# One compare instruction for the eight one-hots of a group, in the passes without weights

### Which function is being tuned?

```python
def spmm(edge_row, edge_col, edge_val, dense):          # layer 0, twice, over src, with edge_weight
    return segment_sum(edge_val[:, None] * dense[edge_col], edge_row)
...
for l in range(3):                                      # layer 1, three times, over dst, unweighted
    agg = segment_sum(h[src], dst) * inv_deg
    h = h @ W_self[l] + agg @ W_neigh[l] + bias[l]
    if l < 2:
        h = relu(h)
...
w = dinv_sqrt[row] * dinv_sqrt[col]                     # layer 2, once, over src
h = segment_sum(w[:, None] * x[col], row)
h = h @ W + b
...
msg = einsum('nf,rfo->rno', h, weight)[rel_type, src] * norm * gate   # layer 3, over dst, weighted
agg = relu(segment_sum(msg, dst))
```

### What was edited?

In the passes without weights, `hot` makes the eight one-hots of a group by a single compare of `iota` (read again for each of the eight) with eight key columns (each read for 128 elements). It signals once for a group, and so does `hot` in the passes with weights, where the eight instructions stay. TensorE waits for the group's signal.

```diff
                 def hot(g, k, used):
                     dve.wait_ge(half_sums, 2 * used)
+                    if weight is None:
+                        nc.vector.tensor_tensor(
+                            onehot[:, GROUP * k:GROUP * (k + 1), :],
+                            iota[:, :].rearrange("p (o e) -> p o e", o=1).to_broadcast([P, GROUP, P]),
+                            key[:, ds(GROUP * g, GROUP)].rearrange("p (j o) -> p j o", o=1).to_broadcast(
+                                [P, GROUP, P]), ALU.is_equal).then_inc(hots, 1)
+                        return
                     for j in range(GROUP):
-                        o, s = onehot[:, GROUP * k + j, :], GROUP * g + j
-                        if weight is None:
-                            ins = nc.vector.tensor_scalar(o, iota[:, :], key[:, ds(s, 1)], None, ALU.is_equal)
-                        else:
-                            ins = nc.vector.tensor_scalar(o, iota[:, :], key[:, ds(s, 1)], weight[:, ds(s, 1)],
-                                                          ALU.is_equal, ALU.mult)
-                        ins.then_inc(hots, 1)
+                        s = GROUP * g + j
+                        ins = nc.vector.tensor_scalar(onehot[:, GROUP * k + j, :], iota[:, :], key[:, ds(s, 1)],
+                                                      weight[:, ds(s, 1)], ALU.is_equal, ALU.mult)
+                    ins.then_inc(hots, 1)
...
                         for h in range(2):
-                            pe.wait_ge(hots, l * STEPS + GROUP * g + HALF * (h + 1))
+                            pe.wait_ge(hots, l * GROUPS + g + 1)
                             pe.wait_ge(added, l * STEPS + GROUP * g + HALF * (h + 1))
```

### What does the profiler show before the change?

How to read it: one execution, slowest core, us unless ns; L and a number is a source line. 1 busy time by engine, 2 the same in 40 slices (tenths; PEclk the granted TensorE clock), 3 DMA queues, 4 the chain that set the end, 5 groups by cost and what they waited for, 6 DMA issues and landing times. The chain is left out here.

```text
span 11977.8 us, 119376 instructions
## 1 busy us (share of the span) xinstructions
PE 5743.3 (48%) x25508; PEld 4051.3 (34%) x25508; DVE 5417.6 (45%) x15109; ACT 1113.3 (9%) x3281; POOL 6683.9 (56%) x7017
## 2 busy tenths in 40 slices
PE   5230034443444544445454544443444499984444
PEld 4220023332333433334343433332333344443333
DVE  6940044444444634444444444445444433334445
ACT  0020000000000300002000110001000033320000
POOL 2777766665666466664666556664666500016665
PEclk7565567776777867778777777776677799997767
DMA  1131023333333333222333223333333322223333
GB/s 42 15 78 10 2 81 89 88 89 99 87 89 87 110 91 87 85 86 78 87 88 87 77 86 87 87 88 95 88 89 88 99 90 92 92 93 88 89 88 98
DMA packets 516728, 978.78 MB, mean 82 GB/s; under 512 B 140114, under 2 KB 325849, under 8 KB 516450
## 3 DMA queue, kind: packets, MB, share of 16 engines
q0 software_dynamic: 306496, 769.08, 23.1%
q1 hardware_dynamic: 195286, 191.16, 4.9%
q10 hardware_dynamic: 14852, 17.47, 0.5%
HBM read 811.17 MB, written 173.07 MB: 82 GB/s over the span
## 5 line engine op out<-in xcount | busy, mean ns | idle before, releaser
L803 POOL DMA_INDIRECT ring<-table,stage x4992 | 4734.1, 948 | 2791.2 <-issue 1510.1
L1383 PE MATMUL ps_sum<-ring,onehot 128*128 128x256 f32 x11648 | 3758.8, 486 | 4959.6 <-DVE acc L1131 3119.1
L1383 PEld LDWEIGHTS ps_sum<-ring,onehot 128*128 128x128 f32 x11648 | 2790.6, 249 | 5891.5 <-issue 5316.6
L1131 DVE TENSOR_TENSOR acc<-acc,ps_sum 128x256 f32 x4992 | 2097.8, 420 | 2673.2 <-issue 1408.8
L777 POOL DMA_INDIRECT by_srcD<-ring,stage x800 | 975.0, 1219 | 274.1 <-issue 228.4
L803 POOL DMA_INDIRECT ring<-rel_table,stage x832 | 788.9, 948 | 498.0 <-ACT stage L628 253.2
L815 POOL COPY acc<-zeros 128x256 f32 (+1 forms) x245 | 122.6, 500 | 1471.2 <-ACT nh L691 1044.9
L1339 PE MATMUL ps_sum<-ring,nhT 128*128 128x512 bf16 x3920 | 943.2, 379 | 0.6
L1117 DVE TENSOR_SCALAR onehot<-iota,early 128x128 f32<-128x128 f32 x1664 | 489.0, 360 | 359.1 <-issue 337.8
L1339 PE MATMUL ps_M<-W,nhT 128*128 128x256 bf16 x4116 | 550.1, 287 | 134.1 <-DVE nt L1086 72.1
L1115 DVE TENSOR_SCALAR onehot<-iota,D_key 128x128 f32<-128x128 f32 x2496 | 544.7, 298 | 145.1 <-issue 135.5
(11 more groups left out here) (174 smaller groups left out, 3692.1 us busy)
## 6 DMA issues: line engine op xcount, KB each, us to landing
rel_table<-onehot SPq DMA_DIRECT2D x392, 256.0 KB, 2.1
ring<-table,stage POOLq DMA_INDIRECT x4992
table<-nt SPq DMA_DIRECT2D x245, 128.0 KB, 1.7
ring<-rel_table,stage POOLq DMA_INDIRECT x832
by_srcD<-ring,stage POOLq DMA_INDIRECT x800
nx<-in_x_dram SPq DMA_DIRECT2D x96, 128.0 KB, 2.0
splitD<-ring SPq DMA_DIRECT2D x24, 384.0 KB, 2.9
table<-acc SPq DMA_DIRECT2D x1, 6272.0 KB, 20.3
```

The source lines that it names most:

```text
L803: nc.gpsimd.indirect_dma_start(out=ring[:, slot, :], out_offset=None, in_=table, in_offset=bass.IndirectOffsetOnAxis(ap=stage[:, slot:slot ...
L1131: nc.vector.tensor_tensor(a, a, ps_sum[:, j:j + 1, :], ALU.add).then_inc(added, 1)
L1383: ins = nc.tensor.matmul(ps_sum[:, j, :], onehot[:, GROUP * (k % 2) + j, :], ring[:, GROUP * k + j, :], start=True, stop=True)
```

### How fast was the old version?

| what | value |
|---|---|
| median time | 10527.59 us |
| profiled execution, its span | 11977.8 us |
| GpSimd busy | 6683.9 us (56%) |
| TensorE matmul busy | 5743.3 us (48%) |
| VectorE busy | 5417.6 us (45%) |
| ScalarE busy | 1113.3 us (9%) |
| one-hots without weights (line 1115) | 3328 instructions, 744.4 us busy in all |
| adds into the accumulator (line 1131) | 4992 + 832 instructions, 420 ns each |
| first and last gather start | 1540.6 and 11933.2 us |

### Did it help?

Change in run time: +1.3%.

The changed kernel takes 10672.82 us (median of four, 10659.66 to 10675.92) against 10530.14 us for the kernel before, measured beside it (10516.74 to 10533.79): ratio 1.0134, 95% interval 1.0122 to 1.0146. It is slower by 142.7 us. That is 0.34 us for each of the 416 groups without weights.

What follows compares the result with a forecast made beforehand. The prediction took GpSimd to set the pace in the four passes without weights, VectorE's saving being off the path. To the timed 10527.59 us it added 70 us of interference: 10600 us, range 10380 to 10760.

Steps and rivals of the forecast that it cites:

- GpSimd paces the passes without weights: Four passes without weights: a group of eight gathers costs GpSimd about 10 us, VectorE 5.7 us, so GpSimd sets the pace.
- the profiled waits for staged indices (1472.8 us): GpSimd's profiled waits behind TensorE and VectorE: nearly gone unprofiled, as 11977.8 us less them is almost the timed 10527.59.
- the way to a faster kernel: If 840 us of staging waits are partly real, a fifth back less 50 us gives about 10410 us; faster: chance 0.30.
- the compare is shorter than the eight one-hots but off the path: VectorE, 416 groups: 1212 ns against at most 2384 ns, gaining up to 1.2 us each, about 490 us, off the path.
- The size of the interference: Compare slowing GpSimd's gathers: taken as 0.17 us per group, 70 us, from possible 50 to 250 us.
- The waiting out: GpSimd sits out what is left of a compare it meets, about half of 1212 ns: 0.6 us per group, 250 us.
- the spread rate: Scatters beside back-to-back compares took 1301 against 1177 ns; spread over time, 0.12 us per group, 50 us.

### Why the prediction named the cause and mis-sized it

The main cause of the slowdown: VectorE's long compare has both operands in SBUF, and a gather that starts while it runs waits until it ends. The changed kernel took 142.7 us more, and its gathers held GpSimd 162.6 us longer. With iota in PSUM in pass 5 and nothing else changed, the longest gather of that pass fell from 1997 to 976 ns and the pass from 1078.7 to 1039.4 us. With the eight short one-hots back and the single signal kept, the kernel took 10511.2 us, against 10512.2 us for the kernel before.

- That GpSimd paces the passes without weights: right. The kernel before was profiled a second time, with a span of 10505.8 us; there such a pass takes 1042.4 to 1043.3 us, which is 832 gathers of 1.25 us each. Within the changed kernel's pass 5 GpSimd waits for nothing but its own issue.
- That the profiled waits for staged indices (1472.8 us) are hardly there in a timed run: right, from the arithmetic 11977.8 - 1472.8 = 10505 us. The second profiled execution had just that span, and 83.5 us of such waits. So the way to a faster kernel that the prediction gave a chance of 0.30, fewer VectorE instructions shortening these waits, had nothing to win: the changed kernel has 87.4 us of them.
- That the compare is shorter than the eight one-hots but off the path: right, and its length was taken well (1212 ns from the nearest row, 1219 measured). VectorE's total fell from 5319.9 to 5119.5 us and the kernel did not get faster for it.
- The size of the interference is the term that failed. The prediction took 0.17 us for a group, 70 us in all, between 0.12 us (spread over time) and 0.6 us (the gather waits out what is left of the compare). Measured: 0.39 us of GpSimd for a group (162.6 / 416), 0.34 us of the timed difference. The waiting out was the right mechanism, and its 0.6 us was too high; the spread rate, to which the choice of 0.17 us leant, was the wrong one.

The 0.12 us came from the histogram of the kernel before, where VectorE makes such compares back to back while GpSimd scatters. It is no rate of the interference. This is that stretch of its first timeline:

```profile
299.67 1.31 POOL L777 DMA_INDIRECT by_srcD<-ring,stage  x1 [0.30 <-issue]
299.85 12.98 DVE L950 TENSOR_TENSOR ring<-iota,acc 125x392 bf16<-125x392 f32 x16
...
301.28 1.31 POOL L777 DMA_INDIRECT by_srcD<-ring,stage  x1 [0.30 <-issue]
...
302.90 1.30 POOL L777 DMA_INDIRECT by_srcD<-ring,stage  x1 [0.30 <-issue]
```

VectorE repeats a pair of compares every 12.98 / 8 = 1.62 us, and the scatters start every 1.61 or 1.62 us, where a free one takes 1.18 + 0.30 = 1.48 us. GpSimd has fallen into VectorE's step: 172 of the 175 scatters between 250 and 550 us end 1.05 to 1.07 us after the end of the pair's long compare (1.21 us), so each starts during that compare and waits for its end, and only the 0.13 us by which its own period is shorter shows. The durations of 1301 ns told the difference of two periods and not the strength of the interference. The equal spacing of 1.61 us was the sign of it, and was there to be read.

For a lone compare among eight gathers the sum is another one. A held gather ends 0.82 us after the compare and a free one lasts 0.95 us, so the last 0.13 us of the compare cost nothing. The other 1.22 - 0.13 = 1.09 us can meet a gather's start, of which there is one in 1.25 us, and cost half of their length on average: 1.09 x 1.09 / (2 x 1.25) = 0.48 us at a random time, an estimate of 198 us in all. It measured 0.40 us by the excess of the long gathers (167 / 416), because the moments are not random: only 50 of the 416 compares began 0.8 to 1.1 us after a gather's start, where the next one loses 0.69 to 0.90 us on average, and evenly spread moments would put 100 there. The square in this sum was then tested. For two compares of 684 ns it gives 102 us and for eight of 284 ns 32 us; GpSimd's gathers took 78 and 24 us more, against 163 us for the one long compare. The sum is a fifth to a third too high each time, but the proportions come out (for the eight in part by chance, as some gathers waited there for two or more compares in a row).

### What carries over to other kernels?

Where GpSimd issues gathers on the path, one merged VectorE instruction can cost more than the many that it replaces. If it is tensor with tensor and both operands lie in SBUF, its price is, as an estimate that came out a fifth to a third too high here, the square of its length less 0.13 us, over twice the gather's period. Reading one of the two from PSUM took the price away at the same length, and cutting the instruction in halves took half. And before a rate of interference is taken from a stretch where two engines repeat, look at whether they run in step; before a wait is taken from a profile, at whether its span fits the timed median.

### What did the runs show of the hardware?

- A gather on GpSimd with its row numbers in SBUF that starts while a VectorE compare with both operands in SBUF has more than 0.13 us to go ends 0.82 us after the compare; this made it up to 1.05 us longer (2002 instead of 947 ns). A gather that started before the compare kept its 0.95 us, even where the compare came 0.1 us after its start.
- A compare that began within 0.03 us of a gather's start was itself held: it ended 1.26 us after that start and lasted up to 1.287 instead of 1.218 us (23 times).
- The same compare with one operand in PSUM lasted as long (1217 ns, median) and stopped no gather (at most 976 ns). Adds with one operand in PSUM stopped none either (966 meetings, at most 0.013 us).
- Short instructions that overlap in a row can hold a gather back together: 1.50 us beside eight compares of 284 ns.
- Instructions of about the same length differ by their form: eight tensor-with-tensor compares of 284 ns added 24.4 us to the gathers, eight compares of 279 ns with one number for each partition 1.3 us.
- One profiled execution of the kernel before stood 1450 us above the timed median with 1472.8 us of waits on GpSimd; the next had neither.
